# Turning the first attention's results by 32x32 blocks on VectorE instead of by TensorE

## The chip, the cores and the metric

The kernel runs on one core of a Trainium2 chip. The metric is the device time of one execution in microseconds (us), over three runs. TensorE multiplies and can turn a 128x128 tile with an identity matrix, VectorE and ScalarE work elementwise, POOL (GpSimd) and SP (SyncE) issue DMAs here, POOL also does some elementwise work. SBUF is the memory on the core (128 partitions), PSUM takes TensorE's results, DRAM is outside.

## The reference, cut to what matters

Eight entries of 1024 rows with 384 features go through two layers of attention with 12 heads of 32 features, each after a normalisation:

```python
h = jnp.maximum(_layernorm(x, axis=-1), 0.0)
x = x + L0(h, adj)     # q, k, v with biases; scores / sqrt(32) + beta * adj, masked where adj <= 0; softmax; times v
h = jnp.maximum(_layernorm(x, axis=-1), 0.0)
x = x + L1(h, adj)     # q, k, v; scores * 384**-0.5 + adj; softmax; times v; then o @ Wo.T + bo
```

`x + L0(h, adj)` has to be formed row by row ([1024, 384] of an entry), while the first attention yields its results turned: features on the partitions, queries along the row.

## The kernel before

The program is five stages one after the other: `project` of layer 0, `attend` of layer 0, `project` of layer 1, `attend` of layer 1 (with a guarded form that is passed by here), `finish`. Each engine has its own written order of instructions in each stage; semaphores tie them together.

**Attention (`attend`).** A group is one entry and 4 of the 12 heads (HG = 4), so there are 24 groups (GROUPS); group r belongs to entry r // 3. A group is worked in 4 chunks of 256 queries (CHUNK), a chunk in 8 tiles (CT = 8; 4 heads x 2 blocks of 128 queries), 768 tiles in all. For each tile TensorE makes scores (L1007), VectorE adds the bias and takes the maximum (`negate`, L923), ScalarE the exponential (L882), TensorE turns the result in two halves (L1020), VectorE or ScalarE copies each half (L769). TensorE runs 3 tiles ahead with scores (AHEAD), the copies 3 tiles behind (TRAIL). The values' products of a chunk (L1034) fall in the next chunk. `divide(d)` of chunk d follows two chunks later at its tile 2 and gives `out_t[:, d % 2]`: 128 partitions (head j, feature f) x 256 queries. Its divisor comes by way of DRAM: VectorE inverts the sums and transposes them by 32x32 blocks (`invert`, L934), SP stores them (`store_inverse`, L790) and loads them again spread out (`load_divisor`, L795).

SP issues all DMAs of the attention in one order, chunk by chunk: the next queries (`load_queries`, L157); in the last chunk of a group the next group's keys (`load_keys`, L164), one of four ahead of each of these; `store` of chunk cc - 2 (L784); `store_inverse` of chunk cc - 1; `load_divisor` of chunk cc - 1. Once per entry 8 loads of the adjacency follow. `store` writes `out_t` as one DMA of 128 rows of 1 KB to `scratch.o` (the trace calls it attended_t). POOL makes the bias of the next entries in the first attention (L184 to L188).

**Second projection (`project`, layer 1).** 20 slots per entry: 12 qk units (u = 0..11; nine matmuls of 512 columns each, L637) and 8 v units (nine matmuls of 384 columns), each into one of 4 banks of `unit_ps`. The orders: entry 0 has its v units first and then 12 qk units in slots 8 to 19; entries 1 to 6 have two qk, one v in turn (the last pair of ten slots has two v behind it); entry 7 has 12 qk units and then 8 v units. Two qk units make a pair, which ScalarE (`qk_high`, L450) and VectorE (`qk_low`, L541) write into one of two buffers `parts` (k_st_shared in the trace), stored with one DMA of 1 MB (L302).

Between the units of entry e the next entry's rows are made ready. `look(e + 1, t)`: TensorE turns the attention's results of tile t with three transposes (`turn_att`, L621) into one of two banks of `att_ps`, VectorE adds them to x (L493) and takes the statistics (L495). Looks fall in slots 0 to 7, in entry 0 two each in slots 8 to 11. Then `variance`, ScalarE's root, `invert`, `normalise` (L513), TensorE's `turn_h` (L630, from slot 11 on, in entry 0 from slot 12), ScalarE's `relu_high` and VectorE's `relu_low` (L518). Entry 0's own rows are made ready at the start of the stage, with tiles 0 to 3 first. POOL stores x1 (`store_x1`, L382) and loads the attention's results (`load_att`, L369 and L370) and x (L377) for later entries. The results of entry 0 are loaded by SP during the last groups of the attention (`load_for_projections`, L803 and L804). The first projection is the same without the attention's results.

## Time and profile before

| what | us |
|---|---|
| median of three runs | 3659.05 (3657.62 to 3661.76) |
| the profiled execution, its own time | 3655.77 |
| its span in the trace | 3654.0 |
| TensorE matmul busy | 3612.0 (99%) |
| VectorE busy | 3151.0 (86%) |
| ScalarE busy | 2926.3 (80%) |
| POOL busy | 802.8 (22%) |
| loads of the divisor, issue to landing, median | 1.9 |
| stores of 1 MB of q parts in the second projection, issue to landing, median | 4.5 |

The first projection fills the trace's time up to about 337 us, the first attention up to 1762, the second projection up to 2120, the second attention up to 3544, `finish` the rest. Busy shares are means over stages that differ; TensorE's ends are modelled, so that its busy time says less than the spacing of its starts. The mean granted clock of TensorE is 0.997.

### The profile page before, as it was taken

What the parts mean: (1) busy time and instruction counts of PE and PEld (TensorE: products, weight loads), DVE (VectorE), ACT (ScalarE), POOL (GpSimd) and SP (SyncE); (2) the same over time, 40 slices, a digit from 0 to 9 for tenths busy, and PEclk for the clock granted to TensorE, in tenths of its full rate; (3) what the DMA queues carried; (4) which work ended last, traced back from release to release, by engine and by line L of the source; (5) the groups of instructions that cost most, each with busy time, mean ns of one, the idle gap of its engine ahead of it and who ended that gap; (6) DMA issues with size and microseconds to landing.
All of it is one profiled execution on the core that took longest, in us unless ns stands there. A gap on an engine that the chain in (4) does not pass through costs nothing. (4 is left out here: it accounts for less than half of the span.)

```text
span 3654.0 us, 86830 instructions
## 1 busy us (share of the span) xinstructions
PE 3612.0 (99%) x31685; PEld 2867.5 (78%) x31685; DVE 3151.0 (86%) x5865; ACT 2926.3 (80%) x5373; POOL 802.8 (22%) x406
## 2 busy tenths in 40 slices
...
GB/s 259 272 240 195 152 92 152 89 153 95 149 100 145 101 145 105 136 107 125 200 323 318 256 156 129 139 111 140 109 137 112 135 107 136 109 141 100 144 80 334
DMA packets 338631, 569.01 MB, mean 156 GB/s; under 512 B 60448, under 2 KB 244512, under 8 KB 338208
## 3 DMA queue, kind: packets, MB, share of 16 engines
q1 hardware_dynamic: 324768, 517.74, 45.4%
...
q14 instruction: 157, 1.29, 0.1%
...
## 5 line engine op out<-in xcount | busy, mean ns | idle before, releaser
L923 DVE CUSTOM_DVE_ANT_0 rows_attend<-s_ps_attend,bias_shared 128x1024 f32<-128x1024 f32 x1536 | 1842.0, 1218 | 53.4 <-PE s_ps_attend L1007 3.2
L882 ACT ACTIVATE rows_attend<-rows_attend,neg_max_attend 128x1024 f32<-128x1024 f32 x1536 | 1784.8, 1162 | 2.1 <-DVE neg_max_attend L923 2.1
L1020 PEld LDWEIGHTS t_ps_attend<-ident_shared,rows_attend 128*128 128x128 f32 x12288 | 1402.3, 141 | 323.1 <-ACT rows_attend L882 162.3
L1020 PE MATMUL t_ps_attend<-ident_shared,rows_attend 128*128 128x128 f32 x12288 | 1615.1, 274 | 4.6 <-ACT rows_attend L882 2.0
L769 ACT COPY probs_attend<-t_ps_attend 128x512 f32<-128x512 f32 x1920 | 1119.5, 583 | 123.3 <-PE t_ps_attend L1020 122.4
L1007 PE MATMUL s_ps_attend<-k_st_shared,q_st_shared 128*128 128x512 f32 x3072 | 1087.2, 435 | 6.1 <-PEq L203 3.3
L769 DVE COPY probs_attend<-t_ps_attend 128x512 f32<-128x512 f32 x1152 | 792.2, 688 | 133.6 <-PE t_ps_attend L1020 133.1
L1034 PE MATMUL o_ps_attend<-probs_attend,v_attend 128*32 128x256 f32 x12288 | 742.2, 382 | 1.9 <-DVE probs_attend L769 1.9
L1034 PEld LDWEIGHTS o_ps_attend<-probs_attend,v_attend 128*32 128x32 f32 x12288 | 361.0, 109 | 336.8 <-issue 139.4
L1007 PEld LDWEIGHTS s_ps_attend<-k_st_shared,q_st_shared 128*128 128x128 f32 x3072 | 464.0, 191 | 8.7 <-issue 6.8
L637 PE MATMUL unit_ps_project<-h_t_project,w_parts_project 128*128 128x512 f32 x1728 | 429.3, 398 | 0.0
L184 POOL TENSOR_SCALAR mask_shared<-bias_shared 128x1024 f32<-128x1024 f32 x64 | 232.8, 3637 | 803.5 <-issue 465.2
L637 PEld LDWEIGHTS unit_ps_project<-h_t_project,w_parts_project 128*128 128x128 f32 x1728 | 317.0, 188 | 63.6
L1517 POOL TENSOR_TENSOR bias_shared<-bias_shared 128x384 f32<-128x384 f32 x32 | 38.4, 1231 | 1435.1 <-POOLq L1069 1427.6
L882 ACT ACTIVATION_READ_ACCUMULATOR rows_attend<-rows_attend,neg_max_attend 128x1 f32 x1536 | 305.8, 199 | 0.0
L186 POOL TENSOR_SCALAR bias_shared<-bias_shared,beta_shared 128x1024 f32<-128x1024 f32 x64 | 237.3, 3708 | 6.2
L637 PE MATMUL unit_ps_project<-w_parts_project,h_t_project 128*128 128x384 f32 x1152 | 228.4, 346 | 0.0
L450 ACT ACTIVATE k_st_shared<-unit_ps_project 128x512 fp32r<-128x512 f32 x96 | 57.3, 598 | 203.4 <-PE unit_ps_project L637 180.1
L448 ACT ACTIVATE bias_shared<-unit_ps_project,qk_bias_project 128x512 fp32r<-128x512 f32 x96 | 66.0, 688 | 185.9 <-PE unit_ps_project L637 182.2
L637 PEld LDWEIGHTS unit_ps_project<-w_parts_project,h_t_project 128*128 128x128 f32 x1152 | 201.7, 191 | 2.3 <-issue 0.6
L188 POOL TENSOR_TENSOR bias_shared<-bias_shared,mask_shared 128x1024 f32<-128x1024 f32 x64 | 153.5, 2399 | 5.3
L541 DVE SCALAR_TENSOR_TENSOR bias_shared<-unit_ps_project,qk_bias_project,bias_shared 128x512 fp32r<-128x512 f32 x96 | 72.0, 750 | 88.8 <-ACT bias_shared L448 88.2
...
## 6 DMA issues: line engine op xcount, KB each, us to landing
q_st_shared<-q_parts SPq DMA_DIRECT2D x768, 128.0 KB, 3.1
k_st_shared<-k_parts SPq DMA_DIRECT2D x768, 128.0 KB, 2.8
bias_shared<-in_adj SPq DMA_DIRECT2D x128, 512.0 KB, 6.7
...
attended_t<-out_t_attend SPq DMA_DIRECT2D x192, 128.0 KB, 1.7
...
```

Source lines behind the costliest of these rows:

```text
L184: nc.gpsimd.tensor_scalar(shared.mask[:, k % 2], into, 0.0, MASKED, ALU.is_le, ALU.mult).then_inc(shared.masked, 1)
L186: nc.gpsimd.tensor_scalar(into, into, 0.0, shared.beta[:, 0:1], ALU.max, ALU.mult).then_inc(shared.scaled, 1)
L188: nc.gpsimd.tensor_tensor(into, into, shared.mask[:, k % 2], ALU.add).then_inc(shared.bias_ready, 1)
L448: nc.scalar.activation(high, unit_ps[:, slot % BANKS], ACT.Identity, bias=qk_bias[:, tensor, fg:fg + 1]).then_inc(high_ready, 1)
L541: nc.vector.scalar_tensor_tensor(parts[:, k % 2, 1, columns], unit_ps[:, slot_of_qk(e, u) % BANKS], qk_bias[:, tensor, fg:fg + 1] if layer ...
L637: last = nc.tensor.matmul(out, stationary(s, c), moving(v, c), start=(k == 0), stop=(k == len(passes) - 1))
L769: return engine_copy(probs[:, t // CT % 2, t // QT % HG, keys, t % QT * P:(t % QT + 1) * P], t_ps[:, (2 * n + half) % T_BANKS].rearrange(" ...
L882: nc.scalar.activation(rows[:, n % 4], rows[:, n % 4], ACT.Exp, bias=neg_max[:, n // TILES % 2, t:t + 1], scale=-1.0, accum_out=row_sums[: ...
L923: nc.vector.tensor_tensor_reduce(out=rows[:, n % 4], in0=s_ps[:, n % 2], in1=shared.bias_of(layer, b)[:, q], scale=-1.0, scalar=BIG, op0=A ...
L1007: last = nc.tensor.matmul(s_ps[:, n % 2, half * HALF:(half + 1) * HALF], q_st[:, j, q * P:(q + 1) * P], k_st[:, j, half * HALF:(half + 1) ...
L1020: last = nc.tensor.transpose(t_ps[:, (2 * n + half) % T_BANKS, k * P:(k + 1) * P], rows[:, n % 4, half * HALF + k * P:half * HALF + (k + 1 ...
L1034: last = nc.tensor.matmul(o_ps[j * HD:(j + 1) * HD, 0:CHUNK], v[:, r % 2, kt, j * HD:(j + 1) * HD], probs[:, d % 2, j, kt], start=(kt == 0 ...
```

## The change

The first attention now stores its results as rows in a new DRAM tensor `scratch.rows` [B, N, D]. `store` issues one DMA per head, four for a chunk; each writes 32 partitions x 8 blocks of 32 values (128 bytes) to the 32 columns of its head. For entries 1 to 7 the blocks are stored as they lie in `out_t`, so that inside each 32x32 block rows and columns are still exchanged. For entry 0 (the first 12 chunks, TURNED) VectorE exchanges them before the store: `turn_out`, a transpose by 32x32 blocks from `out_t` to `out_rows`, one tile after `divide`. `divide` now counts on a semaphore `divided`, on which TensorE's next values wait too, and waits for the four DMAs of the earlier store of its buffer.

In the second projection `turn_att`, its 192 transposes on TensorE and `att_ps` are gone. VectorE adds entry 0's results straight from SBUF; for entries 1 to 7 it first exchanges the blocks of the tile (`nc.vector.transpose` of 128x384 into `att_turned`), 56 times, and then adds. `load_att` is one DMA of 256 rows per piece in place of two, and waits for `x_added` in place of `att_turned`.

```diff
--- before.py
+++ after.py
@@ -49,6 +49,7 @@
         self.v = nc.dram_tensor("v_rows", [GROUPS, P, NT * P], F32).ap()
         self.o = nc.dram_tensor("attended_t", [SLOTS, P, CHUNK], F32).ap()
         self.inverses = nc.dram_tensor("inverse_sums", [GROUPS * CHUNKS, HG * QT, P], F32).ap()
+        self.rows = nc.dram_tensor("attended_rows", [B, N, D], F32).ap()
         self.x1 = nc.dram_tensor("x_between", [B, N, D], F32).ap()
 
 
@@ -120,8 +121,11 @@
 
     def attended(self):
 
-        return (self.mask[:].rearrange("p i n -> p (i n)").rearrange("p (s n) -> p s n", n=CHUNK),
-                self.spare(0, NT * D + 3 * KD * D, CHUNKS * CHUNK).rearrange("p (s n) -> p s n", n=CHUNK))
+        return (self.mask[:].rearrange("p i n -> p (i n)")[:, 0:NT // 2 * D].rearrange("p (t d) -> p t d", d=D),
+                self.spare(0, NT * D + 3 * KD * D, NT // 2 * D).rearrange("p (t d) -> p t d", d=D))
+
+    def turned_rows(self):
+        return self.mask[:].rearrange("p i n -> p (i n)")[:, NT // 2 * D:(NT // 2 + 1) * D]
 
     def last_rows(self, i):
 
@@ -223,8 +227,8 @@
             parts = shared.k_st[:].rearrange("p (i s) n -> p i s n", i=2)
             v_out = m.sb("v_out", [P, 2, KD, NT // 2, P])
             first_x = shared.first_rows()
-            att_pair, att_last = shared.attended()
-            att_ps = m.ps("att_ps", [P, 2, HALF])
+            attended = shared.attended()
+            att_turned = shared.turned_rows()
         xs = [first_x, shared.other_rows(layer)]
         h_ts.append(m.sb("h_t1", [P, 2, KD, N], F32R))
         turn_ps = m.ps("turn_ps", [P, 2, HALF])
@@ -237,7 +241,7 @@
             scaled = m.sem("scaled")
         else:
             att_loaded = [m.sem(f"att_loaded{c}") for c in range(CHUNKS)]
-            att_turned = m.sem("att_turned")
+            turned = m.sem("turned")
             x_added = m.sem("x_added")
             x1_stored = m.sem("x1_stored")
         stats_done = m.sem("stats_done")
@@ -364,10 +368,8 @@
         def _(pool):
             def load_att(e, c):
 
-                slots = scratch.o[e * (KD * CHUNKS) + LATE:(e + 1) * (KD * CHUNKS) + LATE].rearrange("s p n -> p s n")
-                pool.wait_ge(att_turned, NT * (e - 1) + (c + 1) * QT)
-                pool.dma_start(att_pair[:, c:2 * CHUNKS:CHUNKS], slots[:, c:2 * CHUNKS:CHUNKS]).then_inc(att_loaded[c], 16)
-                pool.dma_start(att_last[:, c], slots[:, 2 * CHUNKS + c]).then_inc(att_loaded[c], 16)
+                pool.wait_ge(x_added, NT * (e - 1) + (c + 1) * QT)
+                pool.dma_start(attended[c // 2][:, c % 2 * QT:(c % 2 + 1) * QT], scratch.rows[e, c * CHUNK:(c + 1) * CHUNK].rearrange("(t p) d -> p t d", p=P)).then_inc(att_loaded[c], 16)
 
             def load_x(e, i):
 
@@ -404,7 +406,7 @@
                     load_x(1, i)
 
                 for i in range(2):
-                    pool.wait_ge(out_stored[i], 16 * (GROUPS * CHUNKS // 2))
+                    pool.wait_ge(out_stored[i], 16 * HG * (GROUPS * CHUNKS // 2))
                 for e in range(B):
                     for i in range(PIECES):
                         store_x1(e, i)
@@ -489,8 +491,16 @@
                 elif t == 0:
                     dve.wait_ge(x_loaded[e % 2], 16 * PIECES * ((e + 1) // 2 + layer * (B // 2 - 1 + e % 2)))
                 if layer == 1:
-                    dve.wait_ge(att_turned, e * NT + t + 1)
-                    nc.vector.tensor_tensor(x[:, t], x[:, t], att_ps[:, t % 2, 0:D], ALU.add).then_inc(x_added, 1)
+                    if t == 0 and e == 0:
+                        dve.wait_ge(shared.att_loaded, 32)
+                    elif e and t % QT == 0:
+                        dve.wait_ge(att_loaded[t // QT], 16 * e)
+                    att = attended[t * 2 // NT][:, t % (NT // 2)]
+                    if e:
+                        nc.vector.transpose(att_turned, att).then_inc(turned, 1)
+                        dve.wait_ge(turned, (e - 1) * NT + t + 1)
+                        att = att_turned
+                    nc.vector.tensor_tensor(x[:, t], x[:, t], att, ALU.add).then_inc(x_added, 1)
                     dve.wait_ge(x_added, e * NT + t + 1)
                 nc.vector.bn_stats(stats[:, t], x[:, t]).then_inc(stats_done, 1)
 
@@ -608,19 +618,6 @@
 
         @block.tensor
         def _(pe):
-            def turn_att(e, t):
-                if t == 0 and e == 0:
-                    pe.wait_ge(shared.att_loaded, 32)
-                elif e and t % QT == 0:
-                    pe.wait_ge(att_loaded[t // QT], 32 * e)
-                if e * NT + t >= 2:
-
-                    pe.wait_ge(x_added, e * NT + t - 1)
-                for g in range(KD):
-                    att = att_pair[:, g * CHUNKS + t // QT] if g < 2 else att_last[:, t // QT]
-                    last = nc.tensor.transpose(att_ps[:, t % 2, g * P:(g + 1) * P], att[:, (t % QT) * P:(t % QT + 1) * P], ident[:])
-                last.then_inc(att_turned, 1)
-
             def turn_h(e, t):
                 pe.wait_ge(h_ready, e * NT + t + 1)
                 if e * NT + t >= 2:
@@ -661,15 +658,10 @@
 
             if layer == 0:
                 pe.wait_ge(shared.ident_loaded, 16)
-            else:
-                for t in range(6):
-                    turn_att(0, t)
             for t in range(3):
                 turn_h(0, t)
             for t in range(NT):
                 multiply_v(0, t)
-                if layer == 1 and t + 6 < NT:
-                    turn_att(0, t + 6)
 
                 if t == 0:
                     turn_h(0, 3)
@@ -684,9 +676,6 @@
                     else:
                         multiply_v(e, n)
                     if e + 1 < B:
-                        if layer == 1:
-                            for t in looks(e, slot):
-                                turn_att(e + 1, t)
                         for t in turns(e, slot):
                             turn_h(e + 1, t)
     return m.sems, qk_stored, v_stored
@@ -713,6 +702,8 @@
         inverse_t = m.sb("inverse_t", [P, 2, HD])
         divisor = m.sb("divisor", [P, 2, CHUNK])
         out_t = m.sb("out_t", [P, 2, CHUNK])
+        if layer == 0:
+            out_rows = m.sb("out_rows", [P, 2, CHUNK])
         s_ps = m.ps("s_ps", [P, 2, N])
         t_ps = m.ps("t_ps", [P, T_BANKS, HALF])
         o_ps = m.ps("o_ps", [P, HALF])
@@ -738,6 +729,7 @@
         spread_turned = m.sem("spread_turned")
         out_ready = m.sem("out_ready")
         out_stored = [m.sem(f"out_stored{i}") for i in range(2)]
+        divided = m.sem("divided") if layer == 0 else out_ready
         if layer == 1:
             flagged = m.sem("flagged")
             flags_turned = m.sem("flags_turned")
@@ -745,6 +737,9 @@
             parts_low = m.sem("parts_low")
         QK_IN = 16 * 4
         GROUPS_PAST, ENTRIES_PAST = layer * GROUPS, layer * B
+        OUT = 16 * HG if layer == 0 else 16
+
+        TURNED = KD * CHUNKS if layer == 0 else 0
         LAST = GROUPS * TILES
         LAST_CHUNK = GROUPS * CHUNKS
         BLOCKS = P // HD
@@ -780,8 +775,21 @@
                 sp.dma_start(v[:, r % 2], scratch.v[r].rearrange("p (t f) -> p t f", t=NT)).then_inc(v_loaded[r % 2], 16)
 
             def store(d):
-                sp.wait_ge(out_ready, d + 1)
-                sp.dma_start(scratch.o[d + LATE], out_t[:, d % 2]).then_inc(out_stored[d % 2], 16)
+                if d < TURNED:
+                    sp.wait_ge(out_ready, d + 1)
+                else:
+                    sp.wait_ge(divided, d + 1)
+                if layer == 1:
+                    sp.dma_start(scratch.o[d + LATE], out_t[:, d % 2]).then_inc(out_stored[d % 2], 16)
+                    return
+
+
+                r, c = d // CHUNKS, d % CHUNKS
+                b, g = r // KD, r % KD
+                source = out_rows if b == 0 else out_t
+                for j in range(HG):
+                    sp.dma_start(scratch.rows[b, c * CHUNK:(c + 1) * CHUNK, g * P + j * HD:g * P + (j + 1) * HD].rearrange("(a l) f -> l a f", l=HD),
+                                 source[j * HD:(j + 1) * HD, d % 2].rearrange("p (a f) -> p a f", f=HD)).then_inc(out_stored[d % 2], 16)
 
             def store_inverse(d):
 
@@ -798,10 +806,8 @@
             def load_for_projections():
                 weights_in, x_in = following
                 sp.wait_ge(shared.bias_ready, B * NT)
-                first = scratch.o[LATE:LATE + KD * CHUNKS].rearrange("s p n -> p s n")
-                pair, last = shared.attended()
-                sp.dma_start(pair, first[:, 0:2 * CHUNKS]).then_inc(shared.att_loaded, 16)
-                sp.dma_start(last, first[:, 2 * CHUNKS:]).then_inc(shared.att_loaded, 16)
+                for half, into in enumerate(shared.attended()):
+                    sp.dma_start(into, scratch.rows[0, half * HALF:(half + 1) * HALF].rearrange("(t p) d -> p t d", p=P)).then_inc(shared.att_loaded, 16)
                 for half in range(2):
                     load_first_rows(sp, shared, shared.first_rows(), x_in, half)
                 for k in V_FIRST:
@@ -849,7 +855,7 @@
                 if c == 1 and r == GROUPS - 2:
 
                     for i in range(2):
-                        sp.wait_ge(out_stored[i], 16 * (KD * CHUNKS // 2))
+                        sp.wait_ge(out_stored[i], OUT * (KD * CHUNKS // 2))
                     sp.wait_ge(negated, (GROUPS - KD) * TILES)
                     if layer == 0:
                         load_for_projections()
@@ -936,14 +942,24 @@
             def divide(d):
                 dve.wait_ge(pv_done, d + 1)
                 if d >= 2:
-                    dve.wait_ge(out_stored[d % 2], 16 * (d // 2))
+                    if d < TURNED + 2:
+                        dve.wait_ge(out_ready, d - 1)
+                    else:
+                        dve.wait_ge(out_stored[d % 2], OUT * (d // 2))
                 if d == LAST_CHUNK - 1:
                     dve.wait_ge(spread_turned, 1)
                     nc.vector.tensor_copy(divisor[:, d % 2], t_ps[:, 0, 0:CHUNK]).then_inc(spread, 1)
                     dve.wait_ge(spread, 2)
                 else:
                     dve.wait_ge(divisor_loaded, 16 * HG * (d + 1))
-                nc.vector.tensor_tensor(out_t[:, d % 2], o_ps[:, 0:CHUNK], divisor[:, d % 2], ALU.mult).then_inc(out_ready, 1)
+                nc.vector.tensor_tensor(out_t[:, d % 2], o_ps[:, 0:CHUNK], divisor[:, d % 2], ALU.mult).then_inc(divided, 1)
+
+            def turn_out(d):
+
+                dve.wait_ge(divided, d + 1)
+                if d >= 2:
+                    dve.wait_ge(out_stored[d % 2], OUT * (d // 2))
+                nc.vector.transpose(out_rows[:, d % 2], out_t[:, d % 2]).then_inc(out_ready, 1)
 
             def copy_half(n, half):
                 if n % CT not in scalar_copies[half]:
@@ -975,6 +991,8 @@
                     invert(cc - 1)
                 if x % CT == DIVIDE_AT and 2 <= cc < LAST_CHUNK:
                     divide(cc - 2)
+                if x % CT == DIVIDE_AT + 1 and 2 <= cc < TURNED + 2:
+                    turn_out(cc - 2)
                 if x == LAST + TRAIL - 1:
                     divide(LAST_CHUNK - 2)
                 if x >= TRAIL:
@@ -1027,7 +1045,7 @@
                     wait_copied(pe, 0, (d + 1) * CT)
                     wait_copied(pe, 1, (d + 1) * CT)
                     if d:
-                        pe.wait_ge(out_ready, d)
+                        pe.wait_ge(divided, d)
                     if d % CHUNKS == 0:
                         pe.wait_ge(v_loaded[r % 2], 16 * (r // 2 + 1))
                 for j in range(HG):
```

## Rows read from the trace of the kernel before

**Rows 1.** Windows by stage: us, busy us (xinstructions) each, PEclk, DMA share, GB/s.
```profile
345.00:1740.00 1395.00, 1392.77 (x13564) 1070.52 (x13566) 1298.71 (x2365) 1334.93 (x2461) 545.68 (x168) 1.00 0.42 122
29.85:336.40 306.55, 306.54 (x1537) 266.58 (x1536) 186.99 (x391) 90.46 (x159) 92.56 (x44) 1.00 0.71 254
1791.89:2119.90 328.01, 325.66 (x1705) 282.32 (x1704) 208.63 (x447) 81.89 (x159) 65.40 (x96) 1.00 0.82 296
1770.00:1775.50 5.50, 4.54 (x17) 4.14 (x18) 5.43 (x11) 1.47 (x3) 1.00 (x2) 0.50 0.96 375
```

**Rows 2.** Timeline of TensorE, second projection: start us, us, engine, line, operation.
```profile
1827.26 2.34 PE L637 MATMUL unit_ps_project<-h_t_project,w_parts_project 128*128 128x512 f32 x9
1829.44 0.38 PE L621 MATMUL att_ps_project<-ident_shared,mask_shared 128*128 128x128 f32 x2
...
1829.68 1.82 PE L637 MATMUL unit_ps_project<-w_parts_project,h_t_project 128*128 128x384 f32 x9
...
2081.84 25.36 PE L637 MATMUL unit_ps_project<-h_t_project,w_parts_project 128*128 128x512 f32 x108
2107.04 12.84 PE L637 MATMUL unit_ps_project<-w_parts_project,h_t_project 128*128 128x384 f32 x72
```

**Rows 3.** Timeline of VectorE, second projection, one look and one qk_low.
```profile
1922.35 0.55 DVE L493 TENSOR_TENSOR bias_shared<-bias_shared,att_ps_project 128x384 f32<-128x384 f32 x1 [0.68 <-PE att_ps_project L621]
1922.94 0.56 DVE L495 BATCH_NORM_STATS2 stats_project<-bias_shared 128x6 f32<-128x384 f32 x1
1923.41 0.67 DVE L541 SCALAR_TENSOR_TENSOR k_st_shared<-unit_ps_project,k_st_shared 128x512 fp32r<-128x512 f32 x1
```

**Rows 4.** Groups of instructions, VectorE's transpose: busy us, mean ns, idle before.
```profile
L934 DVE STREAM_TRANSPOSE inverse_t_attend<-inverse_attend 128x32 f32<-128x32 f32 x190 | 40.3, 212 | 6.5
```

**Rows 5.** Timeline of all engines, start of the second projection.
```profile
1763.95 0.56 DVE L493 TENSOR_TENSOR bias_shared<-bias_shared,att_ps_project 128x384 f32<-128x384 f32 x1 [1.47 <-PE att_ps_project L621]
...
1766.58 1.28 ACT L429 ACT_TABLE_LOAD   x1
...
1768.76 0.20 ACT L429 ACTIVATE std_project<-var_project 128x4 f32<-128x4 f32 x1 [0.89 <-DVE var_project L503]
...
1769.95 1.54 PE L630 MATMUL turn_ps_project<-ident_shared,h_project 128*128 128x128 f32 x6 [1.35 <-DVE h_project L513]
...
1773.01 3.23 PE L637 MATMUL unit_ps_project<-w_parts_project,h_t_project 128*128 128x384 f32 x9
```

**Rows 6.** Timelines of VectorE, TensorE and ScalarE, entry 0 to 1, by start.
```profile
1792.57 1.35 DVE L524 SCALAR_TENSOR_TENSOR w_parts_project<-bias_shared,w_parts_project 128x1152 fp32r<-128x1152 f32 x1
...
1805.43 0.63 DVE L501 BATCH_NORM_AGGREGATE moments_project<-stats_project 128x2 f32<-128x6 f32 x8
...
1808.35 0.94 PE L630 MATMUL turn_ps_project<-ident_shared,h_project 128*128 128x128 f32 x6 [1.21 <-DVE h_project L513]
...
1814.68 0.60 ACT L450 ACTIVATE k_st_shared<-unit_ps_project 128x512 fp32r<-128x512 f32 x1 [4.87 <-DMA q_parts<-k_st_shared]
...
1817.30 0.55 PE L630 MATMUL turn_ps_project<-ident_shared,h_project 128*128 128x128 f32 x3 [1.11 <-DVE h_project L513]
```

**Rows 7.** Timeline of VectorE, first attention: its one wait of a chunk.
```profile
613.16 0.69 DVE L769 COPY probs_attend<-t_ps_attend 128x512 f32<-128x512 f32 x1 [0.67 <-PE t_ps_attend L1020]
```

**Rows 8.** SP's issues by line: ns min/median/max, first and last start.
```profile
L784 SPq DMA_DIRECT2D attended_t<-out_t_attend x192: 356/362/430, 369.7 to 3543.4; - x192
...
L795 SPq DMA_DIRECT2D divisor_attend<-inverse_sums x760: 302/421/1905, 357.1 to 3526.6; - x190
```

**Rows 9.** Timeline of SP's queue, first attention, end of a group.
```profile
390.23 2.40 SPq L795 DMA_DIRECT2D divisor_attend<-inverse_sums  x4
...
399.31 0.36 SPq L784 DMA_DIRECT2D attended_t<-out_t_attend  x1
```

**Rows 10.** DMA queue q1 (packets, MB, share): 354.5 to 357.0 us, then all.
```profile
q1 hardware_dynamic: 64, 0.00, 1.6%
...
q1 hardware_dynamic: 324768, 517.74, 45.4%
```

## The prediction, on record before the changed kernel ran

> **What bounds the kernel now.** I read the windows by stage first. In the first attention TensorE, ScalarE and VectorE are all busy for over 93% of the stretch while the DMA engines are busy for 0.42 of it. In the steady parts of the two projections only TensorE is full (306.54 of 306.55 us, then 325.66 of 328.01 us), with VectorE at about 0.62 and DMA at 0.71 and 0.82 [rows 1]. The second projection has the same products as the first plus the turning of the attention's results, and is 328.0 - 306.6 = 21.5 us longer. That is the most that taking those turns away can give there.
>
> Then the timeline of TensorE in the second projection. A product unit of nine 512-column matmuls starts every 25.20 / 12 = 2.10 us when nothing stands between (from 2081.84 to 2107.04), and 2.42 us after the one before when one `turn_att` (three transposes) stands between, 1827.26 to 1829.68: a turn costs TensorE 0.32 us. Six entries, from slot 0 of entry 1 to slot 0 of entry 7, take (2081.84 - 1827.26) / 6 = 42.43 us each [rows 2]. Twelve qk units of 2.10, eight v units of 12.84 / 8 = 1.60 and eight turns of 0.32 give 40.6; the other 1.8 are the eight `turn_h`. TensorE has no gap in such an entry.
>
> VectorE's timeline of the same stage: in a `look` the sum takes 0.59 us from its start to the next start, the statistics 0.47, a `qk_low` 0.59 (0.67 long, the next begins 0.59 after its start); the wait ahead of the sum (0.68 us) is for TensorE's turn [rows 3].
>
> **Second projection, entries 2 to 7.** Their 48 tiles are looked at in slots 0 to 7 of entries 1 to 6. Removed: 48 turns of 0.32 us, all on the engine that is full: -15.4 us. Added on VectorE: 48 transposes of 128x384. No row has that size. The nearest is the transpose of 128x32, 0.212 us [rows 4]. Bounds: 0.21 (size costs nothing) and 12 x 0.212 = 2.54 (all of it scales with size). The elementwise operations of 384 elements take 0.56 us [rows 3] and are the nearest in length, so I take 0.58 (an estimate), with 0.03 more before the sum can read it. The sum, from its start, I take at 0.53 when both inputs are in SBUF. A look then costs 0.61 + 0.53 + 0.48 = 1.62 us.
>
> Cover: in slots 0 to 7 TensorE needs 6 x 2.10 + 2 x 1.60 = 15.8 us, VectorE 8 x 1.62 + 6 x 0.60 + 2 x 0.47 = 17.5. VectorE falls behind by 1.7 us, less than a slot. What is late is the freeing of `unit_ps`: it has four banks, so TensorE feels nothing until the lag is near three slots (6 us). The first `turn_h` is due in slot 11, 15.8 + 2 x 1.60 + 2 x 2.10 = 23.2 us into the entry; VectorE reaches the first `normalise` at 17.5 + 0.85 (aggregates and variance) + 0.47 + about 0.9 (root, reciprocal, the tile) = 19.7. Hidden, with 3.5 us in hand. The lag also delays the stores of the q and k parts and so ScalarE's next write to `parts`; that buffer comes back two pairs later. I price it at nothing; if the cover goes it is rival C. POOL issues one DMA in place of two per piece, waits for `x_added` in place of `att_turned`, and its next wait, for the store of x1, is for the same count: nothing.
>
> **Second projection, its start.** Entry 0 comes turned already. VectorE's first sum waited 1.47 us for TensorE and can start so much earlier, but the root waits for ScalarE's table load, which ends at 1766.58 + 1.28 = 1767.86; the root moves from 1768.76 to about 1767.9, and the first `turn_h` from 1769.95 with it: -0.9 [rows 5]. After it two more turns (tiles 6 and 7) go, 0.6: -1.5 together. TensorE idles where it now has 18 transposes. Its granted clock is 0.50 in the stretch from 1770 to 1775.5 (the 1.2 GHz level) [rows 1] after the thinly used end of the attention, and the first v product lasts 3.23 us [rows 5] where a later one lasts 1.82 [rows 2]. Should that low stretch last one product longer, it costs 1.4. Bounds -2.5 and +1.4.
>
> **Second projection, entry 0 to 1.** Here two looks fall in each of slots 8 to 11, which last 2.10 us each for TensorE; VectorE needs 2 x 1.62 + 0.60 = 3.84 per slot. It starts at 1793.9, when the weights' low part is done, and reaches the variance after 4 x 3.84 = 15.4 us, at 1809.3 against 1805.43 now. Now the first `turn_h` comes 2.9 us after that, at 1808.35; for variance, root, reciprocal and one tile alone I count 1.9 (0.85 + 0.27 + 0.25 + 0.5), so 1811.2. TensorE stalls longer, and the 8 x 0.32 saved in these slots is lost in the stall. But a second stall follows: ScalarE waits 4.87 us for the landing of the next q store, until 1814.68, and TensorE goes on at 1817.30 [rows 6]. The DMA engines are then saturated with the same bytes as before, so part of the 2.9 is waited out there anyway. Measured at 1817.30 I take +1.0. Bounds: -2.6 (both stalls shrink away) and +3.9 (VectorE's delay passes through).
>
> **First attention, turning of the first entry.** Twelve `turn_out` of 128x256, one slot behind `divide`. Between 0.21 for 32 elements and 0.58 for 384, 256 take 0.44 us, some 0.37 in VectorE's stream. VectorE has one wait of 0.67 us per chunk for TensorE [rows 7], which takes it up if it falls after the turn; if none does, 12 x 0.37 = 4.4. I take +0.5, bounds 0 and 12 x (8 x 0.212 - 0.67) = 12.
>
> **First attention, the stores.** 96 stores of one DMA become 96 x 4, of 256 packets of 128 B each where there were 128 of 1 KB. Issue on SP's queue: 0.36 us is the usual time, 0.42 the median and 1.905 the longest of the divisor's [rows 8]. So a store goes from 0.36 to 1.5 or 1.6 us, and to 7.6 at worst. Behind it on SP's queue wait the next keys, the stores of the inverses, the divisor and the queries. The tightest is the divisor at the end of a group: its loads end at 390.23 + 2.40, land about 2 us later (1.9 is the median), and `divide` needs them just ahead of the store at 399.31, near 398.9 [rows 9]: 4.3 us in hand. For entry 0 the store itself also comes a tile (about 1.8 us) later; 1.8 + 1.2 still fits. Engine time of the packets: the inverses' 128 B ones take 0.016 x 2.5 us x 16 / 64 = 10 ns, which makes 1024 x 10 / 16 = 0.64 us per chunk; the mean packet of this queue takes 0.454 x 3654 x 16 / 324768 = 82 ns, which makes 5.2 us per chunk, 0.35 of it, on top of 0.42 [rows 10]. I take the small end, being the same size: 0 us. Here a rule of the Trainium skill speaks against the change (DMA: Bandwidth & Descriptors, "Specifications"): transfers below 512 B are not at line rate, as they are read, modified and written. By the row of 10 ns the time stays at the sum's 3643.6; by the rule, if it bites, it is rival B's 3678; no row here shows many such writes at once.
>
> **Sum.** -15.4 - 1.5 + 1.0 + 0.5 + 0 = -15.4 us. The profiled execution's 3655.77 us becomes 3640.4. It is 3.3 us below the median of the three runs (3659.05), which becomes **3643.6 us**, 0.42% less. About 0.2% (7.3 us) is what a measurement of this kernel can tell from no change.
>
> **Rivals.**
> B, the small stores hold the divisor: slower. If the four DMAs take 1.9 us each, they end 7.3 us later and the divisor comes 3.0 us after its need; less VectorE's 0.67, 2.3 us at each of 24 group ends is 55 us, 3699 us. If instead the packets cost 5.2 us per chunk ahead of the divisor, with 1.2 of issue: (6.4 - 4.3 - 0.67) x 24 = 34 us, 3678. It decides from about 5.7 us more per store, where it eats the 15.4. For it: SP's queue is in order and the group end full. Against: 10 ns for the same packet size, and the tightest case is one chunk in four. 0.09.
> C, VectorE or the stores become the limit in the second projection: at 1.1 us per transpose the lag in slots 0 to 7 is 21.7 - 15.8 = 5.9 us, close to three slots, and the first `turn_h` comes 0.7 us late, six times; the entry 0 to 1 loses 4.2 more. Or the q and k stores land later, as DMA's 0.82 becomes 0.86 in a shorter stage, and half of the 15.4 goes in stalls. Both give about 3651. For it: ScalarE waits for stores already. Against: mid-stage waits cost TensorE nothing now. 0.20.
> D, the transpose costs 2.54 us: a look takes 3.6; with 12 x 0.60 of `qk_low`, 24 x 0.47 of `v_ready`, `normalise` and `relu_low` and 1 of moments an entry on VectorE is 28.5 + 19.5 = 48 us against 42.4 now, +33 in six entries, +15 in entry 0 and +12 in the attention: about 3719. It decides from about 1.6 us, where eight looks fill TensorE's 39.9 us. Against: an elementwise stream of twelve times the size takes 0.56, so most of the 0.212 must be fixed cost. 0.03.
> E, all goes as in the first projection: both stalls vanish and the start gives its most, -21.5 - 2.0: 3635.6. 0.06.
> The forecast itself: 0.62, own range 3639 to 3649.
>
> The two sides' cases give faster 0.62 + 0.06 + about 0.11 of C = 0.79, same the rest of C and 0.01 more = 0.10, slower 0.11. The range 3636 to 3655 reaches to E, takes in C and leaves out B and D.
>
> **What would show it.** After: an entry period near 39.9 us between the qk units of the second projection; the transpose of 128x384 near 0.58 us and 56 of them; the first attention as long as before within 2 us; stores of 0.36 to 0.45 us per DMA and no idle time ahead of `divide`; a stall near slot 12 of entry 0. Wrong it would be by a wait of `divide` for the divisor at group ends, by stores of more than 1.4 us each, or by gaps on TensorE in every entry of the second projection.

## The result and the profile after

The changed kernel takes 3653.23 us (median of 10 runs, 3646.3 to 3656.47) against 3658.69 us (10 runs, 3655.04 to 3662.29) of the kernel before on the same chip: ratio 0.9984, 95% interval 0.9976 to 0.9992, so 5.5 us less where 15.4 were forecast. A second batch gave 3655.17 against 3657.68 us, ratio 0.9986 (0.9977 to 0.9995). It is faster, by about a third of what the sum said. The profiled execution has a span of 3652.1 us (before 3654.0) and a time of its own of 3653.91 us.

First the page's busy times and its row for the queue q1:

```profile
PE 3597.1 (98%) x31493; PEld 2854.4 (78%) x31493; DVE 3185.0 (87%) x5933; ACT 2927.8 (80%) x5373; POOL 788.9 (22%) x378
...
q1 hardware_dynamic: 414880, 517.76, 46.1%
```

TensorE's work shrank by 14.9 us (3612.0 before) and the span by 1.9: the turns did go, and idle time came in their place (42.0 us of the span before, 55.0 now). The packets of q1 rose from 324768 to 414880, its share by only 0.7 points [rows 10].

The windows by stage (us, busy us of PE, PEld, DVE, ACT and POOL, granted clock, DMA share, GB/s), to be held against [rows 1]:

```profile
345.00:1740.00 1395.00, 1392.00 (x13536) 1069.27 (x13535) 1300.02 (x2370) 1332.78 (x2456) 545.64 (x168) 1.00 0.44 122
...
1797.13:2114.84 317.71, 309.15 (x1537) 268.04 (x1536) 238.13 (x503) 81.93 (x159) 52.18 (x72) 0.99 0.84 306
...
1776.00:1781.00 5.00, 4.03 (x16) 3.62 (x15) 4.93 (x10) 1.47 (x3) 0.07 (x1) 0.50 0.98 375
...
1812.00:1818.50 6.50, 1.83 (x8) 1.73 (x9) 5.91 (x21) 2.03 (x5) 2.17 (x3) 0.66 0.97 358
```

The second projection's window from its first 512-column unit on is now 317.71 us long (328.01 before), but TensorE is busy for only 309.15 of it, where it had been busy for 325.66 of 328.01. VectorE went from 208.63 to 238.13. The last row is the hole that opened: in 6.5 us TensorE works 1.83 us, at a mean granted clock of 0.66.

The groups of VectorE's new work (busy us, mean ns, idle before) show that the change's two unknown prices were sized well: 0.57 us for 128x384 (0.58 was taken), 0.44 for 128x256 (28 more of 128x384 read another buffer, at 566 ns). The sum takes 0.60 us from its start to the next start (rows of entry 0 to 1, below) where 0.53 was taken.

```profile
L503 DVE TENSOR_TENSOR bias_shared<-bias_shared,mask_shared 128x384 f32<-128x384 f32 x60 | 33.5, 558 | 4.3 <-PEq L688 2.4
...
L500 DVE STREAM_TRANSPOSE mask_shared<-mask_shared 128x384 f32<-128x384 f32 x28 | 15.9, 567 | 0.0
...
L962 DVE STREAM_TRANSPOSE out_rows_attend<-out_t_attend 128x256 f32<-128x256 f32 x12 | 5.3, 440 | 0.0
```

TensorE's timeline in the second projection (start us, us, operation, in brackets the idle time before and what ended it), which answers to [rows 2] and [rows 6]:

```profile
1804.65 4.92 PE L634 MATMUL unit_ps_project<-h_t_project,w_parts_project 128*128 128x512 f32 x21
...
1816.67 1.54 PE L627 MATMUL turn_ps_project<-ident_shared,h_project 128*128 128x128 f32 x6 [7.10 <-DVE h_project L523]
...
1817.87 3.72 PE L634 MATMUL unit_ps_project<-h_t_project,w_parts_project 128*128 128x512 f32 x9
...
1833.72 2.57 PE L634 MATMUL unit_ps_project<-h_t_project,w_parts_project 128*128 128x512 f32 x10
...
1872.85 0.52 PE L627 MATMUL turn_ps_project<-ident_shared,h_project 128*128 128x128 f32 x3 [0.41 <-DVE h_t_project L528]
...
1914.10 0.52 PE L627 MATMUL turn_ps_project<-ident_shared,h_project 128*128 128x128 f32 x3 [1.03 <-DVE h_t_project L528]
...
2076.80 3.43 PE L634 MATMUL unit_ps_project<-h_t_project,w_parts_project 128*128 128x512 f32 x14
```

Entry 1 begins at 1833.72 and entry 7 at 2076.80: 40.51 us per entry. Before, entry 1 began at 1824.83, not at 1827.26, which is its slot 1 (below). So the period before was (2081.84 - 1824.83) / 6 = 42.84 us, and six entries gained 257.01 - 243.08 = 13.9 us. From the first 512-column unit to entry 1, however, it is 36.59 us now (1797.13 to 1833.72) and was 32.94 (1791.89 to 1824.83).

Two rows of the kernel before that the comparison needs, the start of entry 1 on TensorE and ScalarE's first instruction of the stage:

```profile
1824.83 2.35 PE L637 MATMUL unit_ps_project<-h_t_project,w_parts_project 128*128 128x512 f32 x9
...
1763.29 1.17 ACT L438 ACTIVATE w_parts_project<-bias_shared 128x1152 fp32r<-128x1152 f32 x1 [6.16 <-PEq L699]
```

The stages from landmark to landmark, in us: A is the first attention from its first score to its last transposes of the inverses, B from there to the first `turn_h`, C to the first 512-column unit, D to entry 7's v units, E the second attention. D holds the entry 0 to 1 and the six entries.

| kernel | A | B | C | D | E |
|---|---|---|---|---|---|
| before | 1423.03 | 8.93 | 21.94 | 315.15 | 1420.39 |
| after | 1427.31 | 9.87 | 21.54 | 304.86 | 1422.80 |
| after, again | 1430.04 | 9.86 | 21.76 | 304.47 | 1421.82 |
| small stores only | 1426.22 | 10.52 | 21.39 | 315.16 | 1420.33 |
| `turn_out` only | 1426.31 | 8.93 | 21.57 | 315.28 | 1420.41 |
| no transposes in the projection | 1427.76 | 9.87 | 21.83 | 298.92 | 1421.08 |
| two entries in the attention | 1431.32 | 9.86 | 21.56 | 300.22 | 1422.09 |
| turn in VectorE's wait | 1425.82 | 9.87 | 21.02 | 303.04 | 1421.82 |
| seven entries, in VectorE's wait | 1426.64 | 9.86 | 20.93 | 300.06 | 1422.74 |
| entry 1 looked at earlier | 1428.56 | 9.86 | 21.55 | 298.93 | 1420.85 |
| loads and last store split | 1428.86 | 8.99 | 20.54 | 299.87 | 1422.17 |
| all | 1428.33 | 8.98 | 21.77 | 299.02 | 1421.97 |

**Entry 0 to 1.** VectorE and ScalarE there:

```profile
1799.07 0.57 DVE L500 STREAM_TRANSPOSE mask_shared<-mask_shared 128x384 f32<-128x384 f32 x1
...
1799.67 0.56 DVE L503 TENSOR_TENSOR bias_shared<-bias_shared,mask_shared 128x384 f32<-128x384 f32 x1
...
1800.27 0.56 DVE L505 BATCH_NORM_STATS2 stats_project<-bias_shared 128x6 f32<-128x384 f32 x1
...
1815.45 0.17 DVE L513 TENSOR_SCALAR var_project<-moments_project 128x8 f32<-128x8 f32 x1
...
1816.14 0.87 DVE L523 TENSOR_SCALAR h_project<-bias_shared,moments_project,rstd_project 128x384 f32<-128x384 f32 x2
...
1812.55 0.60 ACT L452 ACTIVATE k_st_shared<-unit_ps_project 128x512 fp32r<-128x512 f32 x1 [6.43 <-DMA q_parts<-k_st_shared]
...
1815.66 0.21 ACT L431 ACTIVATE std_project<-var_project 128x8 f32<-128x8 f32 x1 [2.51 <-DVE var_project L513]
```

A look starts every 1.67 us (0.60 for the transpose, 0.60 for the sum, 0.47 for the statistics), two looks and a `qk_low` take 3.93 us, and VectorE works without a pause from 1797.33 to the end of the variance. ScalarE's wait for the q store ends at 1812.55, well before the variance: here VectorE alone sets the 7.10 us for which TensorE stands idle. Behind it the first product takes 3.56 us to the next start instead of 2.15, most of it at the 1.2 GHz level.

**The stage's start.** All engines, around the switch from the attention to the projection:

```profile
1766.76 0.42 DVE L955 TENSOR_TENSOR out_t_attend<-o_ps_attend,divisor_attend 128x256 f32<-128x256 f32 x1
...
1767.21 1.78 SPq L791 DMA_DIRECT2D attended_rows<-out_t_attend  x4
...
1769.42 3.27 ACT L440 ACTIVATE w_parts_project<-bias_shared 128x1152 fp32r<-128x1152 f32 x3 [7.50 <-PEq L688]
...
1769.61 0.56 DVE L503 TENSOR_TENSOR bias_shared<-bias_shared,mask_shared 128x384 f32<-128x384 f32 x1 [2.43 <-PEq L688]
...
1774.60 0.20 ACT L431 ACTIVATE std_project<-var_project 128x4 f32<-128x4 f32 x1 [0.61 <-DVE var_project L513]
...
1775.59 1.54 PE L627 MATMUL turn_ps_project<-ident_shared,h_project 128*128 128x128 f32 x6 [9.43 <-DVE h_project L523]
```

SP's last store is four DMAs, 1.78 us, and no engine starts the next stage before SP is done: ScalarE's first instruction comes 3.70 us after the last transposes (1765.72), where it came 2.27 after (1761.02 to 1763.29).

**The step in the attention.** SP's queue, VectorE and TensorE when the next stage's inputs are loaded (`load_for_projections`):

```profile
1674.61 3.26 SPq L791 DMA_DIRECT2D attended_rows<-out_t_attend  x4
...
1684.05 1.96 SPq L803 DMA_DIRECT2D divisor_attend<-inverse_sums  x4
...
1687.56 0.42 DVE L955 TENSOR_TENSOR out_t_attend<-o_ps_attend,divisor_attend 128x256 f32<-128x256 f32 x1 [2.54 <-DMA divisor_attend<-inverse_sums]
...
1688.73 0.63 PE L1038 MATMUL t_ps_attend<-ident_shared,rows_attend 128*128 128x128 f32 x4 [2.17 <-DVE probs_attend L764]
```

The store of four DMAs lasts 3.26 us behind seven large loads, the divisor's loads start at 1684.05, `divide` waits 2.54 us (1.32 before), and TensorE 2.17 us (0.95 before). Over the whole attention, chunk by chunk against the kernel before, 1.85 us go in the first microseconds (clock, below), 1.3 over the first twelve chunks and 1.2 at this place; in between the distance drifts by 0.3 us. SP's issue per DMA (ns, min/median/max; 362 before, [rows 8]):

```profile
L791 SPq DMA_DIRECT2D attended_rows<-out_t_attend x336: 302/451/1787, 550.5 to 1768.5; - x168
```

### The profile page after: what moved, and what is told of

The parts are those of the page before. It is cut to its first block and busy times, and to the rows that moved or that the text cites. A ratio compares the mean times of both kernels' runs of the same rounds, so it can differ in the third digit from the quotient of the medians.

```text
span 3652.1 us, 86756 instructions
## 1 busy us (share of the span) xinstructions
PE 3597.1 (98%) x31493; PEld 2854.4 (78%) x31493; DVE 3185.0 (87%) x5933; ACT 2927.8 (80%) x5373; POOL 788.9 (22%) x378
## 3 DMA queue, kind: packets, MB, share of 16 engines
q1 hardware_dynamic: 414880, 517.76, 46.1%
```

## The experiments

All times are medians beside runs of the kernel before on the same chip (3657.44, 3657.68 and 3658.19 us in the three batches). "Before" and "after" name the kernel that was edited.

**1. After, again.** No edit.

> The changed kernel itself once more, beside the others of this call. In its profile TensorE's clock was granted at half in a stretch at the start of both attentions (1.85 us each), which the profile of before has at neither. Theory A (that is chance: kernels whose first projection is that of before show it at the first attention too): about 3652.5 us, and this time the stretches lie elsewhere or not at all. Theory B (the change brings it): the same stretches again at the same places. The step of 1.2 us in the first attention where the second projection's inputs are loaded comes again in both.

3655.17 us, ratio 0.9986 (0.9977 to 0.9995). The same places recur: B 9.86, D 304.47, the step in the attention, this time 3.5 us instead of 1.2, and the low clock at the start of both attentions, which was named as the sign that the change brings it (more on it below). The step's place stays, and its size has a reason. TensorE waits 2.83 us there, 0.66 more than in after, and then runs at the low clock for a stretch, which the first trace of after doesn't have. The windows behind the wait, after first, then this run (granted clock last but two):

```profile
1689.00:1692.00 3.00, 3.00 (x25) 2.73 (x24) 3.00 (x6) 1.65 (x4) 0.00 (x0) 1.00 0.99 229
```

```profile
1689.00:1692.00 3.00, 2.38 (x15) 2.27 (x16) 3.00 (x5) 0.59 (x2) 0.00 (x0) 0.81 0.95 245
```

The distance to the kernel before grows by 1.9 us with the wait and by 1.6 more over the next tiles. Experiments 4 and 5 have the same two parts.

**2. Small stores only**, in before. The values land in another order inside their slot of `scratch.o`, so that the 128-byte runs of one DMA lie side by side in DRAM, where those of after lie a row of 1536 bytes apart:

```diff
-                sp.dma_start(scratch.o[d + LATE], out_t[:, d % 2]).then_inc(out_stored[d % 2], 16)
+                if layer == 1:
+                    sp.dma_start(scratch.o[d + LATE], out_t[:, d % 2]).then_inc(out_stored[d % 2], 16)
+                    return
+                for j in range(HG):
+                    blocks = scratch.o[d + LATE, j * HD:(j + 1) * HD].rearrange("r (s f) -> (r s) f", f=HD)
+                    sp.dma_start(blocks.rearrange("(a l) f -> l a f", l=HD),
+                                 out_t[j * HD:(j + 1) * HD, d % 2].rearrange("p (a f) -> p a f", f=HD)).then_inc(out_stored[d % 2], 16)
...
```

> The kernel before with one part of the change: each result of the first attention is stored by four DMAs in runs of 128 bytes (its values land in another order inside their slot, so the result differs); the second projection is that of before. Theory A (the stores are hidden in the attention and cost only where SP issues the last four ahead of the next stage): +1 to +2 us, with the second projection's first instruction on every engine about 1.4 us later after the attention's last product. Theory B (the small writes slow the first attention): +4 us or more, all of it inside the first attention, with waits of the division for its divisor. If half of the changed kernel's missing 10 us is the stores', this kernel shows +5.

3663.24 us, ratio 1.0016 (1.0007 to 1.0025): 5.8 us slower. In the trace the step at the input loads is 1.8 us and B is 1.59 us longer; D is the same to 0.01 us. The last two stores on SP and ScalarE's entry into the stage:

```profile
1759.07 8.26 SPq L790 DMA_DIRECT2D attended_t<-out_t_attend  x8
...
1767.76 3.28 ACT L438 ACTIVATE w_parts_project<-bias_shared 128x1152 fp32r<-128x1152 f32 x3 [7.51 <-PEq L699]
```

TensorE's last transposes began at 1764.05, so ScalarE's entry is at +3.71 us, as in after, with TensorE still doing the turns. So the four DMAs cost at both ends. The engine time of the packets is small: q1's share is 46.5% with 415392 packets. Some 90,000 more packets for 0.7 points of 16 engines' 3652 us (after) and for 1.1 points (here) are 4.5 and 7 ns for each packet more, below the 10 ns of the small end [rows 10].

The places are those of theory A, the size is theory B's. These two ends are 1.8 + 1.0 us (B +1.59, C -0.55), the medians say 5.8 (by the interval of the ratio 2.6 to 9.1). The trace, 5.2 us longer than that of before, has most of the rest at the start of the first attention (1.1) and around `finish` (1.2), where TensorE was granted the low clock for longer. Over all executions the mean granted clock is 0.9953 here and 0.9963 in the kernel before beside it, 0.9964 in experiment 3. So small stores come with more of the low clock; which of their waits bring it isn't shown.

**3. `turn_out` only**, in before: twelve transposes of `out_t` at tile 3, their result unused.

> The kernel before with the twelve block transposes of 128x256 of the first entry added on VectorE; nothing reads what they write. Theory A (VectorE's idle 0.67 us per chunk takes them up): 0 to +1 us. Theory B (they fall ahead of a copy for which TensorE waits): 12 x 0.37 = +4.4 us, and TensorE's chunks in the first entry last 0.2 to 0.4 us longer than later ones.

3660.19 us, ratio 1.0006 (0.9997 to 1.0015). In the trace +1.3 us over the first twelve chunks, 0.11 each, and flat after. The term was 0.5. The interval of the medians reaches from nothing to 5.5 us, so that the trace alone gives the size.

**4. After without the transposes in the second projection** (rows of entries 1 to 7 are added with their blocks not exchanged):

```diff
-                    if e:
-                        nc.vector.transpose(att_turned, att).then_inc(turned, 1)
-                        dve.wait_ge(turned, (e - 1) * NT + t + 1)
-                        att = att_turned
```

> The changed kernel without its 56 transposes on VectorE in the second projection: entries 1 to 7 are added with their blocks still exchanged, so the result differs. Theory A (VectorE is short only in entry 0, where two looks fall in a slot; there TensorE's stall of 7.1 us and the low clock behind it come from the transposes): about 5 to 7 us less than the changed kernel, that is -11 to -13 against before, the stall in entry 0 down to 1 or 2 us, and the later entries' period unchanged at 40.5 us. Theory B (VectorE is short in every entry): the period falls to 40.0 as well, 3 us more. Theory C (the time is lost elsewhere, in stores or at the stage's start): no more than 2 us less than the changed kernel.

3648.0 us, ratio 0.9972 (0.9962 to 0.9983). D falls by 5.9 us to 298.92: 4.1 from the first 512-column unit to entry 1 (32.53 us instead of 36.59), 1.9 in the six entries behind it (40.20 us each instead of 40.51), where TensorE now has no wait. The stall of entry 0 shrinks from 7.10 to 3.38 us and no further, and its rows say why (VectorE, ScalarE, TensorE):

```profile
1812.11 0.17 DVE L509 TENSOR_SCALAR var_project<-moments_project 128x8 f32<-128x8 f32 x1
...
1813.01 0.60 ACT L452 ACTIVATE k_st_shared<-unit_ps_project 128x512 fp32r<-128x512 f32 x1 [5.32 <-DMA q_parts<-k_st_shared]
...
1813.50 0.20 ACT L431 ACTIVATE std_project<-var_project 128x8 f32<-128x8 f32 x1
...
1814.50 0.94 PE L623 MATMUL turn_ps_project<-ident_shared,h_project 128*128 128x128 f32 x6 [3.38 <-DVE h_project L519]
...
1815.20 3.56 PE L630 MATMUL unit_ps_project<-h_t_project,w_parts_project 128*128 128x512 f32 x9
```

The variance is ready at 1812.28, but the root stands on ScalarE behind a write into `parts`, which waits 5.32 us for the landing of a q store. Under VectorE's lag lay the store's landing, as the next thing to be late. The product behind 3.38 us of idle time is at the low clock as well (3.36 us to the next start).

**5. Two entries exchanged in the attention**: `TURNED` is 24, entries 2 to 7 as in after.

> The changed kernel with the blocks of two entries, 0 and 1, exchanged in the first attention (24 transposes of 128x256 there), so that entry 0 of the second projection holds no transposes; same result. Theory A (only entry 0 of the second projection is short of VectorE): all that e3_no_transposes gains but for 12 more transposes in the attention at 0 to 0.37 us each: -7 to -13 us against before, the stall in entry 0 down to 1 or 2 us. Theory B (VectorE is short in every entry, or the attention pays for each of its transposes): -3 to -6 us.

3650.75 us, ratio 0.998 (0.997 to 0.9989). D is 300.22, the stall 3.53 us. With eight transposes fewer in slots 8 to 11 of entry 0 the way to entry 1 takes 32.67 us, which is 3.9 of the 4.1 us of experiment 4, though entries 2 to 7 keep their transposes. The next twelve `turn_out` cost 2.3 us in the attention, 0.19 each; part of it is a wait of `divide` of 0.91 us for the divisor at 610.9 us, which after doesn't have.

**6. Seven entries exchanged in the attention**: `TURNED` is 84, still at tile 3.

> The changed kernel with the blocks of entries 0 to 6 exchanged in the first attention (84 transposes of 128x256, one tile behind the division, as now), entry 7's in the second projection; same result. Theory A (each entry's transposes there cost what the first two cost, 1.3 and 2.3 us): 7 x 2 = 14 us in the attention for at most 6 in the second projection, so +5 to +10 us against the changed kernel. Theory B (they are hidden): -4 to -6 us.

3659.13 us, ratio 1.0002 (0.9993 to 1.0012): what the projection gains, the attention loses, 13.6 us over the 84 chunks, 0.16 each, then no more. Most of it comes evenly; four waits of `divide` for the divisor, 0.49 to 1.36 us each (609.1, 788.8, 878.3 and 968.0 us), come in between. VectorE's transpose and its next wait for TensorE:

```profile
611.19 0.44 DVE L962 STREAM_TRANSPOSE out_rows_attend<-out_t_attend 128x256 f32<-128x256 f32 x1
...
616.69 0.69 DVE L764 COPY probs_attend<-t_ps_attend 128x512 f32<-128x512 f32 x1 [0.45 <-PE t_ps_attend L1038]
```

The wait of 0.67 us [rows 7] is still 0.45 long: it comes 5.5 us after the transpose, three tiles on, and takes up little of it.

**7. The turn where VectorE waits**, in after: `turn_out` at tile 6, and SP's store behind the loads of the divisor.

```diff
-                if x % CT == DIVIDE_AT + 1 and 2 <= cc < TURNED + 2:
+                if x % CT == 6 and 2 <= cc < TURNED + 2:
...
                     if j == 0 and cc >= 2:
-                        store(cc - 2)
+                        if layer == 1:
+                            store(cc - 2)
+                        else:
+                            sp.wait_ge(divided, cc - 1)
...
+                    if j == 3 and cc >= 2 and layer == 0:
+                        store(cc - 2)
```

> The changed kernel with `turn_out` three tiles later, ahead of the copy for which VectorE waits 0.67 us in each chunk, and with the first attention's stores issued behind the loads of the divisor, not ahead of them; same result. Theory A (the transposes cost by their place, and the divisor is late where the store's four DMAs are issued ahead of it): the 1.3 us of the first entry go, and the step of 1.2 us at the inputs' loads shrinks to before's: -1.3 to -2.5 us against the changed kernel. Theory B (any work of VectorE costs in the attention): 0.

3650.5 us, ratio 0.998 (0.9971 to 0.9989). The twelve turns now cost 0.2 us instead of 1.3, and the step is 0.15 us instead of 1.2 to 3.5. The two edits were not run apart; that the first acts on the turns and the second on the step is read from the places. New are two waits of `divide` for the divisor, 0.7 us each (431.5 and 962.5 us).

**8. Seven entries, where VectorE waits**: both.

> As e6_turn_where_vector_waits, with entries 0 to 6 exchanged in the attention (84 transposes of 128x256); same result. Theory A (VectorE's 0.67 us of waiting hides 0.37 us in every chunk): 0 to +2 us in the attention and 5 to 6 us less in the second projection: 5 to 8 us below the changed kernel. Theory B (the wait moves and the chunk grows all the same): 84 x 0.15 to 0.2 = +13 to +17 us in the attention, so 5 us or more above it.

3648.24 us, ratio 0.9969 (0.9957 to 0.9981). The same 84 transposes that cost 13.6 us at tile 3 now sit inside 2.8 us of growth over the whole attention, which includes 0.8 us of the step and two waits of `divide` for the divisor of 1.32 and 1.15 us:

```profile
614.51 0.44 DVE L967 STREAM_TRANSPOSE out_rows_attend<-out_t_attend 128x256 f32<-128x256 f32 x1
...
615.29 0.69 DVE L764 COPY probs_attend<-t_ps_attend 128x512 f32<-128x512 f32 x1 [0.34 <-PE t_ps_attend L1043]
```

The transpose lies right ahead of the wait for TensorE and what is left of the wait is 0.34 us. D is 300.06, and the way to entry 1 takes 32.71 us: almost all that the transposes cost the projection is back.

**9. Entry 1 looked at earlier**, in the kernel of 8: the first look of entry 1 ahead of the last v unit, and the low part of the weights for the q units behind slot 12.

> As e7_seven_entries_where_vector_waits, with VectorE's work ahead of entry 1's variance in the second projection shortened: the low part of the third weights (1.27 us) moved from slot 7 to slot 12, and the first look at entry 1 (1.07 us) moved into the 1.24 us in which VectorE waits ahead of the last v unit; same result. Theory A (VectorE's work up to that variance sets TensorE's stall, 3.58 us in e7, and the low clock behind it): the stall shrinks by 2.3 us to about 1.3 us, and 2 to 3.5 us less than e7. Theory B (the stall is set by ScalarE, which waits for a store of the q parts to land): no change.

3647.27 us, ratio 0.997 (0.9958 to 0.9982). TensorE:

```profile
1812.91 0.94 PE L634 MATMUL turn_ps_project<-ident_shared,h_project 128*128 128x128 f32 x6 [1.73 <-DVE h_project L523]
...
1815.25 2.15 PE L641 MATMUL unit_ps_project<-h_t_project,w_parts_project 128*128 128x512 f32 x5 [1.41 <-DVE w_parts_project L534]
```

The stall for the rows is halved (3.58 to 1.73), and a new one of 1.41 stands behind it, for the weights' low part that was moved. The root again waited for ScalarE's q store (until 1811.41). Both waits together are again followed by the low clock: the product behind them takes 3.66 us to the next start. D gains 1.1 us where 2 to 3.5 were expected; the two medians can't be told apart.

**10. Loads split, the last store by two**, in the kernel of 8: the weights of the next stage loaded one chunk after its rows, the last chunk's four DMAs two by SP and two by ScalarE.

> As e7_seven_entries_where_vector_waits, with the weights of the second projection loaded a chunk later than its rows, and the last chunk's four stores issued two by SP and two by ScalarE; same result. Theory A (all engines enter the next stage only when SP has issued its last store, 1.78 us for four DMAs against 0.36 for one; and the divisor lands late behind 4.8 MB of loads): the way from the attention's last product to the first turn_h shortens by about 0.8 us (9.87 to 9.1), the division no longer waits near 1687 us: 1 to 2 us less than e7. Theory B (the stage's change is paced by something else): no change in that way.

3646.17 us, ratio 0.9965 (0.9951 to 0.9978). B is 8.99 us, near the 8.93 of before: the last store was its whole excess. The other half missed. SP, VectorE and TensorE at the place of the step:

```profile
1681.07 1.99 SPq L178 DMA_DIRECT2D bias_shared<-in_wv  x1
...
1686.67 3.67 SPq L168 DMA_DIRECT2D k_st_shared<-k_parts  x8
...
1683.82 0.40 DVE L970 TENSOR_TENSOR out_t_attend<-o_ps_attend,divisor_attend 128x256 f32<-128x256 f32 x1
...
1696.07 1.19 PE L1040 MATMUL s_ps_attend<-k_st_shared,q_st_shared 128*128 128x512 f32 x2 [2.83 <-issue]
```

`divide` has no wait there any more, but the queries and keys of the next group now come after the weights, and TensorE waits 2.83 us at the group's first score: the step is 3.4 us, against 0.8 in the kernel of 8, and TensorE is its victim directly. About 1.4 of it is the low clock behind the wait (the two scores take 1.19 us, elsewhere 0.7). The kind of wait is read from the order of the queue; the profile calls it "issue".

**11. All of it** (9 and 10 together).

> The changes of e8 and e9 together; same result. By both theories A 3 to 5 us less than e7, so 12 to 14 us below before, near 3644 us; that is about the size the prediction gave the change. If the three do not add, a further stall takes their place in entries 2 to 7, where VectorE's relu_low already held TensorE twice for 0.4 to 1.0 us.

3647.73 us, ratio 0.9971 (0.996 to 0.9983). The 3 to 5 us expected against the kernel of 8 didn't come. Experiments 8 to 11 lie within each other's intervals; each is 9 to 12 us faster than the kernel before, and by the ratios some 5 us faster than the change.

## Why the prediction was wrong

The sign and the main term held: the six steady entries gave nearly their whole sum. The forecast failed by what it assumed around them. From entry 0 to 1 it had two thirds of VectorE's delay absorbed and put the low clock behind the longer idle time at nothing. At the stage's start it had the table load as the bound, where VectorE's chain and SP's last store are. In the attention it had the turns mostly covered and the stores free. Term by term, profiled execution against profiled execution:

| step | said | measured |
|---|---|---|
| entries 2 to 7, 48 turns | -15.4 | -13.9 |
| the projection's start | -1.5 | +0.5 (B +0.94, C -0.40) |
| entry 0 to 1 | +1.0 | +3.65 |
| `turn_out` | +0.5 | +1.3 |
| stores | 0 | +1.2 (B's excess is in the second line) |
| sum | -15.4 | -7.2 |
| start of the trace and of both attentions, second attention, finish | 0 | +5.3 |

**Entries 2 to 7.** The turn of 0.32 us is right: in experiment 4, without waits, the six entries are 15.8 us shorter than before. In the change TensorE has two new waits of 0.41 and 1.03 us at entry 2 and 3's rows, 1.44 together: that is most of the difference. They change from execution to execution (0.89 and 0.18 us in the repeat; none in experiment 7, whose second projection is the same, at 40.27 us per entry), so that VectorE's transposes as such cost these entries next to nothing. The waits are rival C's second form, not its first: VectorE's `relu_low` stands behind a `qk_low` that waits for ScalarE, and that for a k store's landing.

```profile
1870.92 0.60 ACT L452 ACTIVATE k_st_shared<-unit_ps_project 128x512 fp32r<-128x512 f32 x1 [4.37 <-DMA k_parts<-k_st_shared]
...
1871.55 0.69 DVE L551 SCALAR_TENSOR_TENSOR k_st_shared<-unit_ps_project,k_st_shared 128x512 fp32r<-128x512 f32 x1 [3.74 <-ACT k_st_shared L452]
```

One number of the working was misread: the period of 42.43 us was taken from slot 1 of entry 1 to slot 0 of entry 7. The true one is 42.84, so that "near 39.9" should have read 40.3; 40.51 was measured. The sum, made from single turns, isn't touched by it.

**Entry 0 to 1, the step that failed most.** +1.0 was said, +3.65 measured. VectorE's lag was sized rightly: the first `turn_h` was put 19.3 us behind the first 512-column unit (1811.2 against 1791.89), it came 19.54 behind (1816.67 against 1797.13), 3.08 later than before. Two things were wrong. The second stall was taken to absorb 1.85 us of that; it absorbed 1.34 (the 1.11 of the stall [rows 6] and 0.23 after it). And TensorE's idle time went from 1.21 to 7.10 us with no price for what that does to its clock: the turn and the product behind it cost 0.50 + 1.41 = 1.91 us more. 3.08 - 1.34 + 1.91 = 3.65. Experiments 4, 5 and 8 show that it is the transposes of these four slots: without them the way from the first 512-column unit to entry 1 takes 32.53 to 32.71 us instead of 36.59, a little less than before (32.94).

**The start.** Said was -0.9 as the root would wait for the table load alone. VectorE's chain from its first sum to the root takes 4.8 us with TensorE's turns and 5.0 without them (1763.95 to 1768.76, 1769.61 to 1774.60), so that this chain and not the table load is the bound; and the first sum can't come before the stage is entered, which waits for SP. That SP's last store stands on that path was not seen: +0.9, shown by experiments 2 and 10.

**Turning in the attention.** 0.11 us per chunk instead of 0.04 (0.16 and 0.19 in experiments 6 and 5). The prediction left open whether VectorE's one wait falls after the turn; it does, but three tiles later, too far to take it up. Moved right ahead of the wait (experiments 7 and 8) it costs some 0.02 us.

**Stores.** Rival B's mechanism is real in one place of the attention: where seven loads of the next stage stand in SP's queue ahead of a store of four DMAs, `divide` waits 2.5 to 3.2 us for the divisor instead of 1.3. That costs 1.2 us, and 3.5 where the low clock follows (experiment 1). At the 24 group ends that the rival was priced for nothing happened; up to 1660 us the trace has a single wait of `divide` for the divisor, of 0.2 us. With more turns or with the store moved (experiments 5 to 11) such waits of up to 2.1 us come at other places too. That the store's place in the queue matters is shown by experiments 2 and 7; whether its issue time or its packets hold the divisor up isn't separated. By experiment 2's medians small stores cost 5.8 us, of which this table has 2.1: its +1.2 is the least certain term. On the packets' size: the Trainium skill (DMA: Bandwidth & Descriptors, "Specifications") has transfers below 512 B off line rate. These runs show little of it: each packet more costs 4.5 to 7 ns of an engine, in a stage that keeps the engines busy for 0.44 of it.

**The 5.3 us outside the sum.** 1.85 + 1.87 of it are the first microseconds of the two attentions. Granted clock is the last but two of the columns, first before, then after:

```profile
338.00:344.00 6.00, 4.55 (x26) 3.36 (x27) 5.13 (x9) 4.94 (x7) 0.00 (x0) 1.00 0.88 300
```

```profile
338.00:344.00 6.00, 4.48 (x14) 3.15 (x15) 4.47 (x7) 3.83 (x6) 0.15 (x1) 0.63 0.75 260
```

The work there is the same, and the kernels of experiments 2 and 3, which change nothing ahead of this stretch, have the low level in it too (0.72 and 0.75). So have all twelve traces of edited kernels (0.60 to 0.78): the profile before is the exception, a better draw. At the second attention's start it is less clear. Before and experiments 2 to 4 have 1.00 there, and so has experiment 9; after, its repeat and experiments 5 to 8, 10 and 11 have the low level. The level does change between kernels with the same wait ahead of it (1.65 us before and after), but that the new second projection makes the low one likelier is not excluded: all three kernels with the old one were spared. The Trainium skill says the like of a start (TensorE: Matmul & The Clock Gate, Part 1): half rate is the default state, activity lifts it, and the loss at a start varies from run to run. The other 1.6 us (+0.4 ahead of the first attention, +0.5 later in the second, +0.7 around `finish`) have no cause that the runs show.

The two profiled executions lie closer together than the kernels do: -1.9 us, against -5.5 by the medians (by the interval of the ratio -8.8 to -2.9; the sum of the change's own terms, -7.2, lies within that). The granted clock goes the same way. The profiles have 0.997 and 0.994; the mean is 0.9965 over 28 executions of before and 0.9947 over the eleven of the repeat beside them. The profiles are thus about 0.001 further apart than the kernels, which is some 3 to 4 us (an estimate: that share of 3655 us). What is left of the distance in clock belongs to the change, in part as the low stretch behind entry 0's stall.

What stays open: whether the change brings the low level at the second attention's start, how much of small stores' 5.8 us comes by the clock, and what draws the level behind a wait of 2.5 to 2.8 us.
